# Node stage of a four-layer GNN kernel: inverse square roots by ScalarE's Sqrt and VectorE's reciprocal in place of GpSimd's power function

## The chip, the core and the metric

The kernel runs on one core of one Trainium2 chip. The metric is the device time of one execution in microseconds (us). Five engines work side by side and are tied by semaphores: PE (TensorE, matmul), DVE (VectorE), ACT (ScalarE), POOL (GpSimd), and SP, whose queue issues most of the DMAs. Each engine takes its own instructions strictly in order, so an instruction that waits holds up everything queued behind it on that engine.

## What is computed

The reference sends 50,000 nodes of 160 features (64 scalars and 32 vectors of three components) through four graph layers with 25,000 edges. Each layer gathers nodes along edges, multiplies, sums per node, and ends in a node stage: a linear map of the node's own row, the sum of its messages, and a normalisation over the 160 features.

```
_layernorm(x):  m = mean(x); v = var(x);  return (x - m) / sqrt(v + eps)
x = _layernorm(x + L0(x)); x = _layernorm(x + L1(x))
x = _layernorm(x + L2(x)); x = _layernorm(x + L3(x))
L2 begins with  s = s - mean(s);  s = s * rsqrt(mean(s*s) + EPS);  v = v * rsqrt(mean(v*v) + EPS)
```

The change is in the node stage of layer 1. That stage computes its own normalisation and also two factors per node that layer 2 needs first: those of the scalar part and of the vector part of the normalised row. So three variances per node go through a power of minus one half.

## The kernel before

The program is a sequence of phases with barriers between them: an edge phase and a node phase per layer, with a few more. The node phase of layer 1 is `node_phase_1` (L778). It walks over 98 chunks of 512 nodes (128 partitions x 4 nodes, T = 4). Chunks are taken in pairs (even, odd) wherever the normalisation is concerned: the statistics of eight nodes per partition are joined at once, 49 pairs in all.

Every engine runs the same software pipeline (`node_pipeline`, L170): at step m it calls its own list of functions, each with a lag, so that a function of lag 2 works on chunk m - 2. The order of the list is the order of the engine's queue.

- **SP**: `load` (lag 0) brings the node rows `xr` and the summed messages `ar`; `store` (lag 10) writes `xn`.
- **PE**: `turn_rows` (lag 0) transposes the chunk into `pta`, `ptb` (L873, L876); `skip` (lag 1) adds three matmuls per node group into `pk` (L885 to L887). `skip` waits for `g`, for the copies `xta`, `xtb`, and for `sums` of two chunks before, which frees its half of `pk`.
- **ACT**: `copy_turned` (lag 0) copies the transposes to `xta`, `xtb` (L899, L901); `normalise` (lag 5) writes `xn` = y * rs + nr (L911).
- **DVE**: `sums` (lag 2) writes `y` (L929); `moments` (lag 2) takes statistics of `y` (L937, L938); `join` (lag 2, odd chunks only) is a row of 16 small instructions (L946 to L972) that ends in the three variances `vq` (128 x 24) and the negative mean `nm`.
- **POOL**: `factors` (lag 0) computes `cf` (L985) and `g` (L988), the messages times their factor; `g` of a chunk waits for `skip` of two chunks before. `deviation` (lag 3, odd chunks only) computes `rs` = `vq` to the power -0.5 (L997), `nr` = `nm` * `rs` (L1000), `root` = `vq` * `rs`, the deviation itself (L1001), and twice the two columns of `xn` for layer 2 (L1009).

In what follows S is `sums`, M `moments`, J `join`, and F `factors`; "pair time" is the time from the end of one J to the end of the next.

Of the kernel before, what the change touches and what calls it, by code (L numbers as in the profile page):

```python
# [19 lines left out]
ALU = mybir.AluOpType  # L20
ACT = mybir.ActivationFunctionType
AX = mybir.AxisListType

P = 128
# [5 lines left out]
XL = D + 2  # L30
# [139 lines left out]
def node_pipeline(eng, stages):  # L170
    pipeline(eng, NC + 1, 2 * RN, stages, RN)
# [606 lines left out]
def node_phase_1(nc, x, agg, xo, wt):  # L778

    with ExitStack() as ctx:  # L780
# [23 lines left out]
        vq = each(2, sb, "vq", [P, 3, 2 * T])  # L804
        nm = each(2, sb, "nm", [P, 2 * T])
        rs = each(2, sb, "rs", [P, 3, 2 * T])
        root = sb("root", [P, 2 * T])
        nr = each(2, sb, "nr", [P, 2 * T])
        xn = each(RN, sb, "xn", [P, T, XL])
        pta = each(2, ps, "pta", [P, B])  # L810
# [10 lines left out]
        st_ok = sem("st_ok")  # L821
        m_ok = sem("m_ok")
        ve_ok = sem("ve_ok")
        rs_ok = sem("rs_ok")
        nr_ok = sem("nr_ok")
        ln_ok = sem("ln_ok")
# [5 lines left out]
        def fence(eng):  # L832

            eng.sem_inc(turn, 1)
# [58 lines left out]
        @block.scalar  # L893
        def _(a):
            def copy_turned(c, r, k, parts):
                u = r % 2
                a.wait_ge(k_ps, due(c - 1))
                a.wait_ge(turned, 2 * c + 1)
                a.activation(xta[u][:], pta[u][:], ACT.Copy).then_inc(xt_ok, 1)  # L899
                a.wait_ge(turned, 2 * c + 2)  # L900
                a.activation(xtb[u][:], ptb[u][:], ACT.Copy).then_inc(xt_ok, 1)  # L901

            def normalise(c, r, k, parts):

                v = r // 2 % 2
                n = (r % 2) * T
                a.wait_ge(rs_ok, 2 * (RN // 2 * k + r // 2) + 1)
                a.wait_ge(nr_ok, RN // 2 * k + r // 2 + 1)
                a.wait_ge(stored[r], 16 * k)
                for t in range(T):  # L910
                    a.activation(xn[r][:, t, 0:D], y[r % R][:, t, :], ACT.Identity, bias=nr[v][:, n + t:n + t + 1], scale=rs[v][:, 0, n + t:n + t + 1]).then_inc(xn_ok, 1)  # L911

            node_pipeline(a, ((0, copy_turned), (5, normalise)))

        @block.vector
        def _(v):
            for _ in range(LEAD):
                fence(v)
            v.tensor_scalar(wt("na_1"), wt("na_1"), 3072.0 / 8.0, None, ALU.mult).then_inc(folded, 1)
            v.tensor_scalar(wt("nb_1"), wt("nb_1"), 3072.0 * 32.0 ** -0.5, None, ALU.mult).then_inc(folded, 1)  # L920
            v.tensor_scalar(a3[:], wt("attr"), 1.0 / 3072.0, None, ALU.mult).then_inc(folded, 1)
            v.wait_ge(folded, 3)

            def sums(c, r, k, parts):
                u = r % 2
                v.wait_ge(k_ps, c + 1)
                v.wait_ge(xn_ok, due(T * (c - 3)))
                for t in range(T):
                    v.scalar_tensor_tensor(y[r % R][:, t, :], pk[u][:, t, 0:D], a3[:, bass.ds(c * T + t, 1)], xr[r][:, t, 0:D], ALU.mult, ALU.add).then_inc(y_ok, 1)  # L929

            def moments(c, r, k, parts):
                n = (r % 2) * T
                s = st[r // 2 % 2]
                v.wait_ge(m_ok, due(NM * (RN // 2 * k + r // 2 - 1)))
                for t in range(T):
                    v.wait_ge(y_ok, T * c + t + 1)
                    v.bn_stats(s[:, n + t, 0, :], y[r % R][:, t, 0:S0]).then_inc(st_ok, 1)  # L937
                    v.bn_stats(s[:, n + t, 1, :], y[r % R][:, t, S0:D]).then_inc(st_ok, 1)  # L938

            def join(p, h, k, r):  # L940

                s = st[h]
                q = vq[h]
                v.wait_ge(st_ok, 4 * T * (p + 1))
                v.wait_ge(m_ok, NM * p)
                v.tensor_tensor(gap[:], s[:, :, :, 1], s[:, :, :, 4], ALU.subtract).then_inc(m_ok, 1)  # L946
                v.tensor_tensor(both[:], s[:, :, :, 1], s[:, :, :, 4], ALU.add).then_inc(m_ok, 1)
                v.tensor_tensor(spread[:], s[:, :, :, 2], s[:, :, :, 5], ALU.add).then_inc(m_ok, 1)
                v.wait_ge(m_ok, NM * p + 1)
                v.scalar_tensor_tensor(gap[:], gap[:], 0.25, gap[:], ALU.mult, ALU.mult).then_inc(m_ok, 1)  # L950
                v.wait_ge(m_ok, NM * p + 2)
                v.tensor_tensor(off[:], both[:, :, 0], both[:, :, 1], ALU.subtract).then_inc(m_ok, 1)
                v.tensor_scalar(half[:], both[:, :, 1], -0.5, None, ALU.mult).then_inc(m_ok, 1)
                v.wait_ge(m_ok, NM * p + 4)
                v.scalar_tensor_tensor(part[:, 0], spread[:, :, 0], 1.0 / S0, gap[:, :, 0], ALU.mult, ALU.add).then_inc(m_ok, 1)
                v.scalar_tensor_tensor(part[:, 1], spread[:, :, 1], 1.0 / V3, gap[:, :, 1], ALU.mult, ALU.add).then_inc(m_ok, 1)
                v.wait_ge(m_ok, NM * p + 5)
                v.scalar_tensor_tensor(off2[:], off[:], 0.25, off[:], ALU.mult, ALU.mult).then_inc(m_ok, 1)
                v.wait_ge(m_ok, NM * p + 8)
                v.scalar_tensor_tensor(mix[:], part[:, 1], 1.5, part[:, 0], ALU.mult, ALU.add).then_inc(m_ok, 1)  # L960
                v.wait_ge(m_ok, NM * p + 9)
                v.scalar_tensor_tensor(third[:], off2[:], 0.16, part[:, 1], ALU.mult, ALU.add).then_inc(m_ok, 1)
                v.wait_ge(m_ok, NM * p + 10)
                v.scalar_tensor_tensor(mix[:], off2[:], 0.6, mix[:], ALU.mult, ALU.add).then_inc(m_ok, 1)
                v.wait_ge(ln_ok, due(2 * (p - 1)))
                v.wait_ge(nr_ok, due(p - 1))
                v.wait_ge(m_ok, NM * p + 12)
                v.tensor_scalar(q[:, 0], mix[:], 0.4, EPS, ALU.mult, ALU.add).then_inc(ve_ok, 1)
                v.scalar_tensor_tensor(nm[h][:], off[:], -0.2, half[:], ALU.mult, ALU.add).then_inc(ve_ok, 1)
                v.wait_ge(ve_ok, 4 * p + 1)  # L970
                v.scalar_tensor_tensor(q[:, 1], q[:, 0], EPS, part[:, 0], ALU.mult, ALU.add).then_inc(ve_ok, 1)
                v.scalar_tensor_tensor(q[:, 2], q[:, 0], EPS, third[:], ALU.mult, ALU.add).then_inc(ve_ok, 1)  # L972
                v.wait_ge(ve_ok, 4 * p + 4)

            node_pipeline(v, ((2, sums), (2, moments), (2, pairs(join))))

        @block.gpsimd
        def _(pool):
            def factors(c, r, k, parts):
                u = r % 2  # L980
                pool.wait_ge(loaded[r], 32 * (k + 1))
                fence(pool)
                pool.wait_ge(k_ps, due(c - 1))
                fence(pool)
                pool.tensor_tensor(cf[u][:], ar[r][:, :, 0], wt("attr")[:, bass.ds(c * T, T)], ALU.mult).then_inc(cf_ok, 1)  # L985
                pool.wait_ge(cf_ok, c + 1)
                fence(pool)
                pool.tensor_tensor(g[u][:], ar[r][:, :, 1:XW], cf[u][:].unsqueeze(2).to_broadcast([P, T, D]), ALU.mult).then_inc(g_ok, 1)  # L988

            def deviation(p, h, k, r):  # L990
                pool.wait_ge(xn_ok, due(2 * T * (p - 1)))
                fence(pool)
                pool.wait_ge(ln_ok, 2 * p)
                fence(pool)
                pool.wait_ge(ve_ok, 4 * (p + 1))
                fence(pool)
                pool.tensor_tensor(rs[h][:], vq[h][:], wt("mhalfn")[:, 0:6 * T].rearrange("p (a t) -> p a t", a=3), ALU.pow).then_inc(rs_ok, 1)  # L997
                pool.wait_ge(rs_ok, 2 * p + 1)
                fence(pool)
                pool.tensor_tensor(nr[h][:], nm[h][:], rs[h][:, 0], ALU.mult).then_inc(nr_ok, 1)  # L1000
                pool.tensor_tensor(root[:], vq[h][:, 0], rs[h][:, 0], ALU.mult).then_inc(rs_ok, 1)  # L1001
                pool.wait_ge(rs_ok, 2 * p + 2)
                fence(pool)
                for b in range(2):
                    n = slice(b * T, (b + 1) * T)
                    to = r - 1 + b
                    pool.wait_ge(stored[to], 16 * k)
                    fence(pool)
                    pool.tensor_tensor(xn[to][:, :, D:XL].rearrange("p t a -> p a t"), rs[h][:, 1:3, n], root[:, n].unsqueeze(1).to_broadcast([P, 2, T]), ALU.mult).then_inc(ln_ok, 1)  # L1009

            node_pipeline(pool, ((0, factors), (3, pairs(deviation))))

# [1792 lines left out]
```

## Time and profile before

| | us |
|---|---|
| median of 3 runs | 5967.41 (5965.01 to 5969.28) |
| the profiled execution | 5982.25 |
| its span in the profile | 5980.2 |
| busy: PE, DVE, POOL, ACT | 5114.8, 4250.9, 3990.3, 3126.6 |
| node stage of layer 1, first to last J | 2087.4 to 2504.4 |

Busy time is the union of an engine's instructions; PE's is modelled, so a busy PE isn't PE at its peak. A row of the timeline gives start, duration, engine, line, operation, output and inputs, and in brackets how long the engine had been idle and which instruction ended that. "x4" merges four instructions in a row.

### The profile page before, as it was taken

Reading aid. Unit: us, or ns where it says so; the run is one execution under the profiler, and the core shown is the slowest. Engines: PE = TensorE matmul, PEld = TensorE weight load, DVE = VectorE, ACT = ScalarE, POOL = GpSimd, SP = SyncE. Lnnn points to the kernel's source line nnn. Section 1 sums busy time; section 2 is a strip of 40 time slices with the busy share of each in tenths; the row PEclk is TensorE's granted clock in tenths of the full one; section 3 lists DMA queues with packets and bytes.
Section 4 is the critical chain, followed back from the end, with each engine's and each line's share of the span. In section 5 each row is a group of like instructions: output and inputs, shape, how many; then the busy total and the mean of one; then the engine's idle time right before and its main releaser. Section 6 shows DMA issues by size and latency. Waiting matters only on the chain. (4 is left out here: it accounts for less than half of the span.)

```text
span 5980.2 us, 127047 instructions
## 1 busy us (share of the span) xinstructions
PE 5114.8 (86%) x29580; PEld 3940.7 (66%) x29580; DVE 4250.9 (71%) x14434; ACT 3126.6 (52%) x6748; POOL 3990.3 (67%) x4641
## 2 busy tenths in 40 slices
PE   8888887887999788699988888859999989999676
PEld 6555556774655588667766666648888867777565
DVE  3577666884554388778876777648888877777688
ACT  5333335763444266545544444337777754444688
POOL 8677776775888688877733554556666658887455
PEclk9888897777999899899997777779999999999899
DMA  8578776773666566455543333323333325554676
GB/s 319 140 120 118 115 112 202 214 215 92 134 126 133 137 226 226 160 152 168 168 145 79 91 89 87 82 75 112 114 109 112 113 89 86 87 86 71 222 256 214
DMA packets 547952, 836.61 MB, mean 140 GB/s; under 512 B 200219, under 2 KB 298611, under 8 KB 544435
## 3 DMA queue, kind: packets, MB, share of 16 engines
q1 hardware_dynamic: 397235, 666.53, 36.1%
q0 software_dynamic: 150528, 167.91, 17.2%
q8 instruction: 75, 1.23, 0.1%
q14 instruction: 114, 0.93, 0.1%
HBM read 463.62 MB, written 369.33 MB: 139 GB/s over the span
## 5 line engine op out<-in xcount | busy, mean ns | idle before, releaser
L340 POOL DMA_INDIRECT agg<-summed,cidx x392 | 634.7, 1619 | 217.5 <-issue 109.1
L1161 POOL DMA_INDIRECT xg<-x,gidx x588 | 606.3, 1031 | 219.1 <-issue 167.6
L423 DVE TENSOR_TENSOR pr<-pf,ws 128x512 f32<-128x512 f32 x196 | 135.4, 691 | 478.7 <-ACT ws L464 273.7
L1172 POOL DMA_INDIRECT agg<-summed,cidx x196 | 318.5, 1625 | 77.5 <-issue 57.3
L1821 POOL DMA_INDIRECT old_a<-agg,cidx_a x196 | 188.3, 960 | 259.1 <-DMA agg<-new_a,cidx_a 109.5
L1827 POOL DMA_INDIRECT agg<-new_a,cidx_a x196 | 194.2, 991 | 239.8 <-DVE new_a L1923 182.4
L1336 ACT ACTIVATE ob<-po 128x416 f32<-128x416 f32 (+1 forms) x392 | 197.8, 504 | 293.9 <-PE po L1413 158.2
L539 PEld LDWEIGHTS pc<-ob,same 128*128 128x128 f32 x1960 | 279.3, 194 | 85.5 <-issue 85.5
L539 PE MATMUL pc<-ob,same 128*128 128x161 f32 x1960 | 303.0, 310 | 7.6 <-ACT summed L477 7.6
L517 PE MATMUL ph<-hs,wsb 64*128 64x512 f32 x392 | 236.1, 684 | 85.1 <-ACT ws L464 82.4
L1399 PE MATMUL ph<-esT,wsb 128*128 128x512 f32 x588 | 303.4, 598 | 2.3 <-DMA trow<-in_src_r 2.3
L1867 DVE TENSOR_REDUCE top_a<-pm_a 128x8 f32<-128x1024 f32 x196 | 238.6, 1220 | 64.4 <-PE pm_a L2001 64.1
L1322 ACT ACTIVATE ws<-ph 128x512 f32<-128x512 f32 x294 | 176.9, 602 | 171.8 <-PE ph L1399 167.6
L1270 DVE TENSOR_TENSOR pr<-pf,ws 128x512 f32<-128x512 f32 (+1 forms) x245 | 168.2, 687 | 137.8 <-PE pf L1387 107.9
L2561 POOL TENSOR_TENSOR rsa_n<-var_n,wsb 128x8 f32<-128x8 f32 x98 | 160.4, 1637 | 145.5 <-DVE var_n L2494 145.5
L2113 PE MATMUL pk_n<-wsb,xta_n 128*128 128x96 f32 x784 | 161.2, 288 | 106.6 <-ACT xtb_n L2128 106.5
L510 PE MATMUL pf<-ts,wsb 128*128 128x512 f32 x392 | 239.0, 694 | 8.4 <-ACT ts L450 7.8
L645 PE MATMUL pk_n<-wsb,xta_n 128*128 128x64 f32 x784 | 175.2, 313 | 81.1 <-DVE y_n L700 79.9
L325 POOL DMA_INDIRECT xg<-in_x,gidx x196 | 201.8, 1030 | 62.9 <-issue 60.2
L325 POOL DMA_INDIRECT xg<-x,gidx x196 | 196.7, 1003 | 63.9 <-issue 61.5
L1970 ACT ACTIVATE share_a<-gap_a 128x32 f32<-128x32 f32 x98 | 22.5, 229 | 399.1 <-DVE gap_a L1907 399.1
L885 PE MATMUL pk_n<-g_n,wsb 128*128 128x160 f32 x784 | 183.9, 316 | 48.8 <-POOL g_n L988 47.6
(365 smaller groups left out, 17910.1 us busy)
## 6 DMA issues: line engine op xcount, KB each, us to landing
ar_n<-agg SPq DMA_DIRECT2D x194, 322.0 KB
agg<-zero SPq DMA_DIRECT2D x50, 768.0 KB
ar_n<-agg SPq DMA_DIRECT2D x97, 384.0 KB
agg<-zero SPq DMA_DIRECT2D x50, 704.0 KB
ar_n<-agg SPq DMA_DIRECT2D x97, 352.0 KB
agg<-zero_h SPq DMA_DIRECT2D x25, 1288.0 KB, 5.4
agg<-zero SPq DMA_DIRECT2D x50, 644.0 KB
x<-xn_n SPq DMA_DIRECT2D x97, 324.0 KB, 2.8
```

The source lines that it names most:

```text
L325: pool.indirect_dma_start(xg[r][:, t, :], None, x, bass.IndirectOffsetOnAxis(ap=gidx[r][:, t:t + 1], axis=0)).then_inc(gathered[r], 16)
L340: pool.indirect_dma_start(agg, bass.IndirectOffsetOnAxis(ap=cidx[r][:, t:t + 1], axis=0), summed[u][:, t, :], None, compute_op=ALU.add).th ...
L510: pe.matmul(pf[:], wt(f"f{g + 1}_{l}"), ts[r % 2][:, g, :], start=True, stop=True).then_inc(f_ps, 1)
L517: pe.matmul(ph[:], wt(f"w{g + 1}_{l}"), hs[NH - 1][:], start=True, stop=True).then_inc(w_ps, 1)
L539: last = pe.matmul(pc[:, t, 0:W], same[u][:, s, t * P:(t + 1) * P], ob[u][:, s, 32:32 + W], start=(s == t), stop=(s == T - 1))
L1161: pool.indirect_dma_start(xg[s][r][:, t, 0:XR], None, x, bass.IndirectOffsetOnAxis(ap=gidx[s][r][:, t:t + 1], axis=0)).then_inc(gathered[r ...
L1172: pool.indirect_dma_start(agg, bass.IndirectOffsetOnAxis(ap=cidx[r][:, t:t + 1], axis=0), summed[u][:, t, :], None, compute_op=ALU.add).th ...
L1336: a.activation(ob[u][:, t, :], po[:, t % 2, 0:TW], ACT.Copy).then_inc(ob_ok, 1)
L1399: pe.matmul(ph[:, (r + g) % 2 if l == 2 else 0], wt(f"w{g + 1}_{l}"), esT[r][:], start=True, stop=True).then_inc(w_ps, 1)
L1821: pool.indirect_dma_start(old[r][:, t, 0:W], None, table, bass.IndirectOffsetOnAxis(ap=cidx[r][:, t:t + 1], axis=0)).then_inc(old_in[t // ...
L1827: pool.indirect_dma_start(table, bass.IndirectOffsetOnAxis(ap=cidx[r][:, t:t + 1], axis=0), new[r % 2][:, t, :], None).then_inc(sent, 16)
L1867: v.tensor_reduce(top[u][:, t, 0:H], pm[t % 2][:], AX.X, ALU.max).then_inc(top_ok, 1)
```

## The change

In `deviation` on POOL the power (L997) and `root` (L1001) go. ACT takes the square roots of the three variances (`sd`, 128 x 24, double buffered) in a new `deviation` that stands first in its list, with lag 3. DVE takes their reciprocals in a new function `inverse`, also lag 3, between `sums` and `moments`. POOL keeps `nr` and the two columns of `xn`, which now use `sd` in place of `root`.

```
 ACT, new, first in the list:
+    def deviation(p, h, k, r):
+        a.wait_ge(ve_ok, 4 * (p + 1))
+        a.wait_ge(ln_ok, due(2 * (p - 1)))
+        a.activation(sd[h][:], vq[h][:], ACT.Sqrt).then_inc(sd_ok, 1)
-    node_pipeline(a, ((0, copy_turned), (5, normalise)))
+    node_pipeline(a, ((3, pairs(deviation)), (0, copy_turned), (5, normalise)))
 DVE:
+    def inverse(p, h, k, r):
+        v.wait_ge(sd_ok, p + 1)
+        v.wait_ge(xn_ok, due(2 * T * (p - 1)))
+        v.wait_ge(ln_ok, due(2 * (p - 1)))
+        v.wait_ge(nr_ok, due(p - 1))
+        v.reciprocal(rs[h][:], sd[h][:]).then_inc(rs_ok, 1)
-    node_pipeline(v, ((2, sums), (2, moments), (2, pairs(join))))
+    node_pipeline(v, ((2, sums), (3, pairs(inverse)), (2, moments), (2, pairs(join))))
 POOL, deviation:
-    pool.wait_ge(ve_ok, 4 * (p + 1))
-    pool.tensor_tensor(rs[h][:], vq[h][:], wt("mhalfn")..., ALU.pow).then_inc(rs_ok, 1)
-    pool.wait_ge(rs_ok, 2 * p + 1)
+    pool.wait_ge(rs_ok, p + 1)
     pool.tensor_tensor(nr[h][:], nm[h][:], rs[h][:, 0], ALU.mult).then_inc(nr_ok, 1)
-    pool.tensor_tensor(root[:], vq[h][:, 0], rs[h][:, 0], ALU.mult).then_inc(rs_ok, 1)
-    pool.wait_ge(rs_ok, 2 * p + 2)
```

**ACT, after the first chunks of the stage.** Before, the queue holds only copies (`xta`, `xtb`) and normalisations (`xn`):

```order
L911 ACTIVATE xn2_n1<-y2_n1,nr1_n1,rs1_n1 128x160 x4
L899 ACTIVATE xta0_n1<-pta0_n1 128x512
L901 ACTIVATE xtb0_n1<-ptb0_n1 128x512
L911 ACTIVATE xn3_n1<-y3_n1,nr1_n1,rs1_n1 128x160 x4
L899 ACTIVATE xta1_n1<-pta1_n1 128x512
```

Now, at the same place, with the line numbers of the changed kernel:

```order
L912 ACTIVATE xn2_n1<-y2_n1,nr1_n1,rs1_n1 128x160 x4
L917 ACTIVATE sd0_n1<-vq0_n1 128x24
L900 ACTIVATE xta0_n1<-pta0_n1 128x512
L902 ACTIVATE xtb0_n1<-ptb0_n1 128x512
L912 ACTIVATE xn3_n1<-y3_n1,nr1_n1,rs1_n1 128x160 x4
L900 ACTIVATE xta1_n1<-pta1_n1 128x512
```

The square root stands ahead of the next two copies. One ACT_TABLE_LOAD stands ahead of the first square root of the stage and none ahead of the others.

**DVE, from the end of J to the next M.** Before:

```order
L969 SCALAR_TENSOR_TENSOR nm1_n1<-off_n1,half_n1 128x8
L971 SCALAR_TENSOR_TENSOR vq1_n1<-vq1_n1,part_n1 128x8
L972 SCALAR_TENSOR_TENSOR vq1_n1<-vq1_n1,third_n1 128x8
L929 SCALAR_TENSOR_TENSOR y0_n1<-pk0_n1,a3_n1,xr4_n1 128x160 x4
L937 BN_STATS st0_n1<-y0_n1 128x6
```

Now:

```order
L975 SCALAR_TENSOR_TENSOR nm1_n1<-off_n1,half_n1 128x8
L977 SCALAR_TENSOR_TENSOR vq1_n1<-vq1_n1,part_n1 128x8
L978 SCALAR_TENSOR_TENSOR vq1_n1<-vq1_n1,third_n1 128x8
L935 SCALAR_TENSOR_TENSOR y0_n1<-pk0_n1,a3_n1,xr4_n1 128x160 x4
L986 RECIPROCAL rs1_n1<-sd1_n1 128x24
L943 BN_STATS st0_n1<-y0_n1 128x6
```

The reciprocal comes after S of the next even chunk, whose work lies between J and it.

**POOL, one pair.** Before:

```order
L988 TENSOR_TENSOR g0_n1<-ar4_n1,cf0_n1 128x640
L997 TENSOR_TENSOR rs0_n1<-vq0_n1,wsb 128x24
L1000 TENSOR_TENSOR nr0_n1<-nm0_n1,rs0_n1 128x8
L1001 TENSOR_TENSOR root_n1<-vq0_n1,rs0_n1 128x8
L1009 TENSOR_TENSOR xn0_n1<-rs0_n1,root_n1 128x2x4
```

Now:

```order
L998 TENSOR_TENSOR cf0_n1<-ar4_n1,wsb 128x4
L1001 TENSOR_TENSOR g0_n1<-ar4_n1,cf0_n1 128x640
L1008 TENSOR_TENSOR nr0_n1<-nm0_n1,rs0_n1 128x8
L1014 TENSOR_TENSOR xn0_n1<-rs0_n1,sd0_n1 128x2x4
L1014 TENSOR_TENSOR xn1_n1<-rs0_n1,sd0_n1 128x2x4
```

Two instructions per pair are gone, and `nr` now waits for DVE with the next `cf` and `g` queued behind it.

## Rows read from the trace of the kernel before

**Rows 1.** Busy by stretch: us, PE, PEld, DVE, ACT, POOL, granted clock, DMA share, GB/s

```profile
930.00:1380.00 450.00, 353.79 (x2287) 334.10 (x2286) 361.70 (x1552) 311.21 (x870) 313.03 (x1061) 0.78 0.66 203
...
2350.00:2400.00 50.00, 44.91 (x378) 43.75 (x377) 42.58 (x239) 30.37 (x68) 44.73 (x52) 1.00 0.71 233
5650.00:5700.00 50.00, 34.90 (x286) 32.21 (x286) 44.32 (x145) 43.84 (x110) 25.73 (x49) 0.99 0.74 253
```

**Rows 2.** Groups of POOL by line, 2093 to 2512: busy us, mean ns, idle before

```profile
L997 POOL TENSOR_TENSOR rs_n<-vq_n,wsb 128x24 f32<-128x24 f32 x48 | 199.8, 4163 | 2.3 <-DVE vq_n L972 2.3
...
L1001 POOL TENSOR_TENSOR root_n<-vq_n,rs_n 128x8 f32<-128x8 f32 x49 | 11.7, 239 | 0.0
```

**Rows 3.** Waits, 2093 to 2512: us in total, times, longest

```profile
PE pk_n L885 <- POOL g_n L988: 47.6, 46, 1.7
```

**Rows 4.** Timeline of POOL over one pair

```profile
2219.55 4.16 POOL L997 TENSOR_TENSOR rs_n<-vq_n,wsb 128x24 f32<-128x24 f32 x1
...
2225.42 1.25 POOL L988 TENSOR_TENSOR g_n<-ar_n,cf_n 128x640 f32<-128x640 f32 x1 [0.18 <-POOL cf_n L985]
...
2228.22 4.16 POOL L997 TENSOR_TENSOR rs_n<-vq_n,wsb 128x24 f32<-128x24 f32 x1
```

**Rows 5.** Timeline of DVE over the same pair

```profile
2221.31 1.26 DVE L929 SCALAR_TENSOR_TENSOR y_n<-pk_n,a_n,xr_n 128x160 f32<-128x160 f32 x4 [0.46 <-PE pk_n L887]
2222.48 0.22 DVE L937 BATCH_NORM_STATS2 st_n<-y_n 128x6 f32<-128x64 f32 x1
...
2223.85 0.19 DVE L946 TENSOR_TENSOR gap_n<-st_n 128x16 f32<-128x16 f32 x1
...
2225.46 1.23 DVE L972 SCALAR_TENSOR_TENSOR vq_n<-vq_n,third_n 128x8 f32<-128x8 f32 x1
2227.01 1.26 DVE L929 SCALAR_TENSOR_TENSOR y_n<-pk_n,a_n,xr_n 128x160 f32<-128x160 f32 x4 [0.32 <-DVE vq_n L972]
```

**Rows 6.** Two lines of DVE: min/median/max ns, first and last start

```profile
L972 DVE SCALAR_TENSOR_TENSOR vq_n<-vq_n,third_n x49: 151/161/1240, 2087.4 to 2504.4; 128x8 f32<-128x8 f32 x49
...
L929 DVE SCALAR_TENSOR_TENSOR y_n<-pk_n,a_n,xr_n x392: 369/376/386, 2079.7 to 2501.3; 128x160 f32<-128x160 f32 x196
```

**Rows 7.** Timeline of the stage's first chunks, before the first power

```profile
2080.11 0.60 ACT L899 ACTIVATE xta_n<-pta_n 128x512 f32<-128x512 f32 x1 [3.31 <-PE pta_n L873]
...
2080.28 0.44 PE L885 MATMUL pk_n<-g_n,wsb 128*128 128x160 f32 x2
...
2080.60 0.59 ACT L901 ACTIVATE xtb_n<-ptb_n 128x512 f32<-128x512 f32 x1
...
2083.13 0.60 PE L873 MATMUL pta_n<-wsb,xr_n 128*128 128x128 f32 x4
...
2083.85 1.25 POOL L988 TENSOR_TENSOR g_n<-ar_n,cf_n 128x640 f32<-128x640 f32 x1 [0.18 <-POOL cf_n L985]
...
2086.85 0.60 PE L873 MATMUL pta_n<-wsb,xr_n 128*128 128x128 f32 x4
```

**Rows 8.** Lines of other stages with like operations: min/median/max ns

```profile
L2466 DVE RECIPROCAL den_n<-den_n x98: 352/353/355, 3961.2 to 4844.0; 128x32 f32<-128x32 f32 x98
...
L667 ACT ACTIVATE ab_n<-th_n x98: 192/205/208, 923.0 to 1363.7; 128x4 f32<-128x4 f32 x98
...
L1970 ACT ACTIVATE share_a<-gap_a x98: 229/229/231, 3206.5 to 3944.0; 128x32 f32<-128x32 f32 x98
...
L2423 ACT ACT_TABLE_LOAD  x1: 1283/1283/1283, 3982.1 to 3982.1; - x1
```

**Rows 9.** Timeline in the node stage of layer 0

```profile
1102.73 1.26 DVE L700 SCALAR_TENSOR_TENSOR y_n<-pk_n,at_n,xr_n 128x160 f32<-128x160 f32 x4 [0.73 <-POOL cf_n L752]
...
1104.04 0.69 PE L645 MATMUL pk_n<-wsb,xta_n 128*128 128x64 f32 x2 [0.74 <-DVE y_n L700]
```

**Rows 10.** Timeline of the end of the stage

```profile
2504.43 0.16 DVE L972 SCALAR_TENSOR_TENSOR vq_n<-vq_n,third_n 128x8 f32<-128x8 f32 x1
...
2509.39 3.40 ACT L911 ACTIVATE xn_n<-y_n,nr_n,rs_n 128x160 f32<-128x160 f32 x8 [3.96 <-POOL rs_n L997]
```

More of the change, by code:

```diff
@@ L806, in node_phase_1 @@
         rs = each(2, sb, "rs", [P, 3, 2 * T])
-        root = sb("root", [P, 2 * T])
+        sd = each(2, sb, "sd", [P, 3, 2 * T])
         nr = each(2, sb, "nr", [P, 2 * T])
@@ L823, in node_phase_1 @@
         ve_ok = sem("ve_ok")
+        sd_ok = sem("sd_ok")
         rs_ok = sem("rs_ok")
@@ L906, in normalise @@
                 n = (r % 2) * T
-                a.wait_ge(rs_ok, 2 * (RN // 2 * k + r // 2) + 1)
+                a.wait_ge(rs_ok, RN // 2 * k + r // 2 + 1)
                 a.wait_ge(nr_ok, RN // 2 * k + r // 2 + 1)
@@ L992, in deviation @@
                 fence(pool)
-                pool.wait_ge(ln_ok, 2 * p)
-                fence(pool)
-                pool.wait_ge(ve_ok, 4 * (p + 1))
-                fence(pool)
-                pool.tensor_tensor(rs[h][:], vq[h][:], wt("mhalfn")[:, 0:6 * T].rearrange("p (a t) -> p a t", a=3), ALU.pow).then_inc(rs_ok, 1)
-                pool.wait_ge(rs_ok, 2 * p + 1)
+                pool.wait_ge(rs_ok, p + 1)
                 fence(pool)
                 pool.tensor_tensor(nr[h][:], nm[h][:], rs[h][:, 0], ALU.mult).then_inc(nr_ok, 1)
-                pool.tensor_tensor(root[:], vq[h][:, 0], rs[h][:, 0], ALU.mult).then_inc(rs_ok, 1)
-                pool.wait_ge(rs_ok, 2 * p + 2)
-                fence(pool)
                 for b in range(2):
@@ L1008, in deviation @@
                     fence(pool)
-                    pool.tensor_tensor(xn[to][:, :, D:XL].rearrange("p t a -> p a t"), rs[h][:, 1:3, n], root[:, n].unsqueeze(1).to_broadcast([P, 2, T]), ALU.mult).then_inc(ln_ok, 1)
+                    pool.tensor_tensor(xn[to][:, :, D:XL].rearrange("p t a -> p a t"), rs[h][:, 1:3, n], sd[h][:, 0, n].unsqueeze(1).to_broadcast([P, 2, T]), ALU.mult).then_inc(ln_ok, 1)
             node_pipeline(pool, ((0, factors), (3, pairs(deviation))))
```

## The prediction

> **What bounds the kernel now.** Only the node stage of layer 1 changes, so I read that stage and nothing of the rest. Busy time by stretch comes first: in 50 us of the steady part POOL is busy 44.73 us, PE 44.91, DVE 42.58, ACT 30.37, at a granted clock of 1.00, that is 2.4 GHz [rows 1]. Three engines look alike there, so the groups and the waits have to tell which one sets the pace. In POOL's groups one instruction per pair, the power, takes 4.163 us, 199.8 us in all, and it waited for its input only 2.3 us in all [rows 2]: when POOL reaches a power, its variances are long there. The table of waits says that PE stood still 46 times for `g`, 47.6 us in total [rows 3]. The timeline of POOL shows the cycle: power at 2219.55, next power at 2228.22, 8.67 us, with everything else of POOL in between and gaps of a few tenths [rows 4]. So POOL's queue is the bound, and PE, DVE and ACT wait for what POOL gives. From the first J to the last, 48 pair times, it is 2504.4 - 2087.4 = 417 us [rows 6], 8.69 us each. That is the number which the change moves.
>
> **What goes.** POOL loses the power, 4.16 us, and `root`, 0.24 us [rows 2], of every pair. What is left on it is about 4 us per pair. POOL stops being the bound, and the question is where the next one lies. It lies close.
>
> **PE alone.** Before the first power of the stage POOL isn't behind yet, and PE runs chunk on chunk: transposes begin at 2083.13 and again at 2086.85 [rows 7], 3.72 us per chunk, **7.44 us per pair**. Nothing in the change touches this.
>
> **DVE alone.** From rows 5: S to the first M instruction 1.17 us (2221.31 to 2222.48); M and the step to J 1.37 (to 2223.85); J itself 1.77, if no instruction of it is held up (its last begins at 2225.46 and has a median of 0.16 [rows 6]); from J's end to the next S 0.32; then S and M of the even chunk, 1.17 and 1.37. That is 7.17 us. New is the reciprocal, 128 x 24. No such row exists; a 128 x 32 one takes 0.353 us [rows 8], the 128 x 16 `gap` takes 0.19 [rows 5]. I take 0.30, near the upper end since it is the same operation. DVE alone: **7.47 us per pair**, as much as PE. Its waits for `sd` cost nothing as long as S (1.17 us) lies between J and the reciprocal, since the square root is done about 0.3 us after J.
>
> **ACT.** The square root costs between 0.205 us (128 x 4) and 0.229 (128 x 32) [rows 8]; I take 0.22. ACT is busy 30 of 50 us, so the work is hidden. The wait is what counts: the square root stands ahead of the copies, so these now come after J. From J's end: about 0.1 to start, 0.22, then both copies, 1.08 from the start of the first to the end of the second (2080.11 to 2081.19) [rows 7], 1.4 us. PE needs them for its next `skip`, but that also waits for S of the even chunk, which ends 0.32 + 1.26 = 1.58 us after J [rows 5]. The copies come 0.2 us earlier, and that S is their cover. If it were gone, PE would wait for the copies instead.
>
> The table load is 1.283 us [rows 8], once, ahead of the first square root. I count it in full, 1.3 us; the least is nothing, if it runs while ACT waits. The Trainium skill, page "ScalarE: Activation LUTs", section "Table sets: the hidden batching unit", asks to batch functions by table set and puts a load at about 2.7 us; by it the result would be 1.4 us later. The row with the duration decides. One load in the stage, as the order of the changed program has it, is no alternation of sets.
>
> **What DVE and POOL do to each other.** This decides the size. The last instruction of J takes 1.23 us where its median is 0.16 [rows 5, 6], and it ends at 2226.69, as the `g` that started 0.04 us before it ends (2225.42 + 1.25 = 2226.67) [rows 4]. The 392 instructions of S, in which only one large input lies in SBUF, stay between 369 and 386 ns [rows 6], though many run beside a `g`. So J's instructions, nearly all with two SBUF inputs, stand still until a `g` that is already running has ended. Today that delay is free, POOL being the bound. After the change it is on the path.
>
> Where does `g` fall then? Once DVE is at all late, PE waits for S of the even chunk, and all is fixed from the end of that S (time 0). PE starts `skip` 0.05 us later, as the row of layer 0 has it (1102.73 + 1.26 to 1104.04) [rows 9]. From the first matmul of `skip` to the `g` that its end releases it takes 3.57 us (2080.28 to 2083.85) [rows 7]. So `g` runs from 3.62 to 4.87. DVE would reach J at -0.09 + 0.30 + 1.37 + 1.17 + 1.37 = 4.12: inside that `g`. The first instruction of J is held until 4.89, the rest of J takes 1.58 more (2224.04 to 2225.62 unheld [rows 5]), then 0.32 and S, 1.26. The next S of an even chunk ends at 4.89 + 1.58 + 0.32 + 1.26 = 8.05. That is the new pair time, **8.05 us**: DVE's own 7.47 and a hold of 0.58. A small delay ahead of J, such as a normalisation that frees `y` late, is swallowed by the hold. The second `g` of a pair can't hold J: it is queued behind `nr`, which waits for the reciprocal, so it runs while DVE is in M and S.
>
> **The sum.** 48 pair times: 48 x (8.69 - 8.05) = 30.7 us less. The end of the stage: today J ends at 2504.59 and the last normalisation at 2512.79, 8.20 us [rows 10]. Then: 0.1 and 0.22 for the square root, half of 3.40 us for a chunk's normalisation that now stands behind it, 3.40 for the last two chunks, 5.4 us; 2.8 us less. Table load 1.3 us more. Together 32.2 us less. The profiled execution took 5982.25 us and would take 5950; the median of the runs shown is 14.8 us (0.25%) lower, 5967.4, and the forecast is 5967.4 - 32.2, about **5935 us**. DMA can carry it: the stage's 233 GB/s at a share of 0.71 become about 250, and layer 3's node stage moves 253 at 0.74 [rows 1].
>
> **Rivals.**
> *PE is the bound.* If J begins with every S on time, it ends just before the next `g` starts, and nothing is held; in the first chunks of the stage that is so. Then the pair time is 7.44 us: 60 us from the pairs and 1.5 from the ends, 5906 us. For it: PE's 3.72 us per chunk is seen. Against it: DVE's own sum, 7.47, is no shorter than PE's, so any lateness (the table load gives 1 us of it at the start) isn't made up, and once late, J meets `g`.
>
> *The hold is nearly a whole `g`.* If J reaches `g` early in its run, the hold is up to 1.25 us and the pair time 7.47 + 1.25 = 8.72: 1.4 us more from the pairs, 1.5 less from the ends, 5967 us, no change. For it: today's holds are of that length. Against it: it needs J 0.5 us earlier against `g` than the rows above put it.
>
> *PE's clock falls, and it gets slower.* In the node stage of layer 0, PE waits for DVE's `y` in nearly every chunk (0.74 us in the row shown), and the granted clock there is 0.78, against 1.00 here [rows 1, 9]. The change makes PE wait for DVE's `y` in this stage too, once per pair in place of the wait for `g`. At 0.78 PE alone would take 7.44 / 0.78 = 9.54 us per pair, 41 us more, 6007 us with the ends. It decides below a mean of 7.44 / 8.69 = 0.86. Against it: by the forecast PE's waits shrink from 1.2 us per pair to 0.6, so it is busier than now, and now the clock is 1.00.
>
> That each square root loads its table anew, 1.28 us each, is excluded: the changed program has one load in the stage.
>
> **How the numbers follow.** The forecast has 0.63, PE as the bound 0.20, the long hold 0.12, the clock 0.05. The forecast's own bounds: without any hold 7.47 us (59 + 1.5 less, 5907 us), and with all unseen steps (reciprocal at 0.35, waits and register instructions of the new functions at 0.06 us each) some 0.4 us longer, 8.45 us, 5955 us. The range from 5904 to 5955 takes in the forecast and PE as the bound. About 0.2% (12 us) is what a measurement can tell from no change. Faster by more than that are the forecast, PE as the bound and a third of the long hold, 0.87; within it the rest of the long hold, 0.08; slower the clock, 0.05.
>
> **What would show it.** In the profile after: 48 pair times between J's first and last instruction of about 8.05 us; POOL's busy share in the stage near a half; PE's waits for `g` gone and waits for `y` in their place; J's *first* instruction long (some 0.8 us) instead of its last; a reciprocal near 0.3 us and no idle time before it. Pair times of 7.44 with no long J would mean PE as the bound. Long instructions in J of 1.2 us would mean the long hold. A clock under 0.9 in the stage would mean the third rival. The forecast is wrong if DVE idles for `sd`, or if PE waits for the copies rather than for `y`.

## The result, and the profile after

| | before | after |
|---|---|---|
| median, us | 5966.21 (4 runs, 5953.64 to 5969.28) | 6088.77 (4 runs, 6080.89 to 6095.82) |
| profiled execution, us | 5982.25 | 6095.82 |

The ratio is 1.0208, with a 95% interval from 1.0194 to 1.0222. The kernel is 123 us slower where 32 us less was forecast, and the time lies outside the range. Both halves of that have to be found: what became of the gain, and where the loss comes from.

In the profiled executions the span grew from 5980.2 to 6093.9 us, by 113.7 us. Of that, 163.0 us more lie in layer 2's node stage and 24.6 us less in layer 1's, both shown below. Another 22.1 us less lie ahead of layer 1's node stage, in code that is the same in both kernels: its first transpose starts at 2071.3 us before and at 2049.2 us after. `b_tail41`, a run of the kernel before with increments added behind that place (below), has it at 2046.6, so these 22 us are a difference between executions and no gain of the change.

**The stage that was changed did gain.** Busy time by stretch of the kernel after, to be held against the middle row of [rows 1]:

```profile
2300.00:2350.00 50.00, 45.60 (x381) 44.21 (x381) 44.69 (x247) 32.57 (x79) 20.13 (x43) 1.00 0.71 238
```

POOL fell from 44.73 to 20.13 us of 50, and the clock kept at 1.00. Single lines of the kernel after, as in [rows 6] and [rows 8] (min/median/max ns, first and last start):

```profile
L978 DVE SCALAR_TENSOR_TENSOR vq_n<-vq_n,third_n x49: 154/159/163, 2066.1 to 2460.7; 128x8 f32<-128x8 f32 x49
...
L952 DVE TENSOR_TENSOR gap_n<-st_n x49: 185/1052/1089, 2064.5 to 2459.1; 128x16 f32<-128x16 f32 x49
...
L986 DVE RECIPROCAL rs_n<-sd_n x49: 289/293/303, 2067.5 to 2461.2; 128x24 f32<-128x24 f32 x49
...
L917 ACT ACTIVATE sd_n<-vq_n x49: 222/223/225, 2066.3 to 2460.9; 128x24 f32<-128x24 f32 x49
L917 ACT ACT_TABLE_LOAD  x1: 1283/1283/1283, 2063.7 to 2063.7; - x1
```

The first two rows matter most. From first to last J it is now (2460.7 - 2066.1) / 48 = 8.22 us per pair; it was 8.69. And the long instruction of J has changed its place: J's last one stays between 154 and 163 ns, J's first one has a median of 1052 ns (but a least of 185: it isn't held in every pair, see the last part). The waits of the stage (us in total, times, longest):

```profile
POOL nr_n L1008 <- DVE rs_n L986: 150.9, 48, 4.8
ACT sd_n L917 <- DVE vq_n L978: 129.0, 49, 3.1
...
PE pk_n L886 <- DVE y_n L935: 25.7, 38, 1.1
```

PE's 47.6 us for `g` [rows 3] are gone and 25.7 us for `y` stand in their place. From the stage's first transpose to the first 128x512 matmul of the edge phase behind it, it takes 442.0 us (2049.2 to 2491.2), before 466.6 (2071.3 to 2537.9): 24.6 us gained.

**The loss is in code that nobody touched.** One line of PE in the node stage of layer 2, first of the kernel before and then of the kernel after:

```profile
L2369 PE MATMUL pf_n<-hts_n,f1s_n x392: 592/592/1167, 3980.7 to 4868.8; 128*128 128x512 f32 x196
```

```profile
L2374 PE MATMUL pf_n<-hts_n,f1s_n x392: 592/592/1167, 3933.2 to 4984.3; 128*128 128x512 f32 x196
```

From first to last start it took 888.1 us, and now 1051.1: 163 us more for the same 392 matmuls. The waits of DVE in that stage name one that the kernel before does not have. Before, the longest sum was:

```profile
DVE hat_n L2508 <- POOL rsa_n L2564: 51.7, 97, 2.0
```

After, the list begins with:

```profile
DVE y_n L2522 <- issue: 107.6, 21, 5.5
DVE hat_n L2513 <- POOL rsa_n L2569: 38.7, 76, 2.0
```

"issue" means that DVE waited for nothing that the profile shows. It did so 21 times, and DVE's loop in this stage has 22 rounds of four chunks, hence 21 jumps back to its head; `y_n` is the head's first work. The timeline of DVE at one of them:

```profile
4233.90 0.85 DVE L2513 TENSOR_TENSOR hat_n<-x_n,rsa_n 128x384 f32<-128x384 f32 x1 [0.55 <-POOL rsa_n L2569]
4239.85 1.26 DVE L2522 SCALAR_TENSOR_TENSOR y_n<-pk_n,wsb,xx_n 128x160 f32<-128x160 f32 x4 [5.10 <-issue]
```

`hat` ends a round and `y` begins the next one, 5.10 us later. In the same stretch a queue with the name "instruction" moves more. DMA of the stage before, and after:

```profile
q14 instruction: 11, 0.09, 0.0%
```

```profile
q14 instruction: 115, 0.94, 0.2%
```

It is 104 packets more, 5 per jump back, of some 8 KB each. So at each jump back instructions are being fetched that were at hand before. What that does to PE shows in busy time by stretch of the stage, before and after, and in the first of PE's waits there, a wait that the list of the kernel before doesn't have:

```profile
3980.00:4880.00 900.00, 886.23 (x6025) 733.05 (x6024) 767.58 (x3115) 693.35 (x1650) 572.21 (x676) 1.00 0.32 107
```

```profile
3932.00:4990.00 1058.00, 962.93 (x6016) 777.13 (x6016) 765.99 (x3096) 692.92 (x1646) 569.65 (x673) 0.91 0.27 92
```

```profile
PE pk_n L2351 <- DVE y_n L2522: 90.7, 21, 4.7
```

PE idles 95 us instead of 14, and its busy time for the same work rises by 77 us, at a granted clock of 0.91 in place of 1.00. The clock falls where PE has stood for `y`. Around the jump back shown above, in stretches of 5 us:

```profile
4230.00:4235.00 5.00, 5.00 (x36) 4.19 (x34) 3.85 (x14) 4.01 (x10) 2.17 (x5) 1.00 0.59 206
4235.00:4240.00 5.00, 1.27 (x10) 0.90 (x9) 0.15 (x1) 2.82 (x7) 2.76 (x3) 0.80 0.06 24
4240.00:4245.00 5.00, 4.42 (x17) 3.91 (x18) 3.77 (x18) 0.04 (x1) 1.22 (x2) 0.50 0.57 185
...
4250.00:4255.00 5.00, 5.00 (x47) 5.00 (x45) 4.05 (x15) 3.33 (x10) 2.86 (x3) 1.00 0.00 0
```

PE is busy 1.27 us of the second stretch; in the third the granted clock is 0.50, that is 1.2 GHz, and in the last it is 1.00 again.

### The profile page after: what moved, and what is told of

It is laid out like the page before. It is cut to its first block and busy times, and to the rows that moved or that the text cites. A ratio compares the mean times of both kernels' runs of the same rounds, so it can differ in the third digit from the quotient of the medians.

```text
span 6093.9 us, 126869 instructions
## 1 busy us (share of the span) xinstructions
PE 5181.4 (85%) x29532; PEld 3984.4 (65%) x29580; DVE 4261.3 (70%) x14483; ACT 3131.5 (51%) x6798; POOL 3778.0 (62%) x4543
## 5 line engine op out<-in xcount | busy, mean ns | idle before, releaser
L2351 PE MATMUL pk_n<-wsb,atb_n 128*128 128x96 f32 x784 | 180.2, 316 | 91.4 <-DVE y_n L2522 90.7
L2374 PE MATMUL pf_n<-hts_n,f1s_n 128*128 128x512 f32 x392 | 229.1, 714 | 0.8 <-ACT htv_n L2422 0.8
```

Of the source, the lines that this page charges most:

```text
L2374: pe.matmul(pf[g][:], f1s[:, g * P:(g + 1) * P], hts[:], start=True, stop=True).then_inc(f_ps, 1)
```

## The theories and the experiments

The change made DVE's program 41 instructions longer (5992 to 6033 in the compiled programs, waits and increments counted), all of them ahead of the loop of layer 2's node stage. Theory 1 says that this shift alone moved the loop to a bad place. Theory 2 says that the changed instructions themselves do something lasting: the square roots' table, the buffers' addresses, the timing. Theory 3 says that the stage differs from execution to execution.

The means is an instruction that does nothing for the result: `fence(v)` increments a semaphore that nobody waits for. The kernel before has eight of them at the start of DVE's program in layer 1's node stage (`LEAD = 8`). "n later" says by how many DVE instructions the loop of layer 2's node stage starts later than in the kernel before.

**Shifted back, shifted alone.** The edit of `a_tail215` on the changed kernel, and of `b_tail41` on the kernel before:

```
     node_pipeline(v, ((2, sums), (3, pairs(inverse)), (2, moments), (2, pairs(join))))
+    for _ in range(215):
+        fence(v)
 and
     node_pipeline(v, ((2, sums), (2, moments), (2, pairs(join))))
+    for _ in range(41):
+        fence(v)
```

> The changed kernel with 215 semaphore increments added on DVE behind its last instruction of the node stage of layer 1. DVE's program had become 41 instructions longer by the change (5992 to 6033, all of them ahead of the loop of layer 2's node stage); with 215 more, the loops of all later stages are shifted by 256 against the kernel before. Theory 1 (the place of DVE's code: the loop of layer 2's node stage has lost its first instructions at each jump back): the stage is back from 1051 us to about 888 us, the 21 idle times of 5 us ahead of y_n are gone, the time is the 5966 us of before less the 25 us that layer 1's stage gained, 5941 us, up to 10 us more for the 215 instructions themselves. Theory 2 (an effect of the changed instructions that lasts: the square roots' table, the buffers' addresses, the timing): the stage stays at 1051 us, the time at 6089 to 6100 us. Theory 3 (it differs from execution to execution): the stage has either length in this kernel's runs and in those of the kernel before.

> The kernel before, its power still on POOL, with 41 semaphore increments on DVE at the same place, so that the loops of the later stages lie where they lie in the changed kernel. Theory 1: the node stage of layer 2 takes 1051 us in place of 888, with 21 idle times of 5 us ahead of y_n; the time is 6089 + 25 = 6114 us (6100 to 6130). Theory 2: nothing happens, 5966 us. Theory 3: either, without rule.

The kernel before was run again beside each group of runs, and the ratios are to these: 5953.06 us beside `a_tail215`, `b_tail41`, `a_lead0` and `a_tail64`, 5958.06 us beside `a_lead4`, `a_tail4`, `a_tail23` and `a64_late_g`, and 5963.02 us beside `b_longer`, `a_lead3` and `a_tail1`.

Measured: `a_tail215` 5947.35 us, ratio to before 0.9987 (0.9978 to 0.9997). `b_tail41` 6109.0 us, ratio 1.0265 (1.024 to 1.0289). The waits of DVE in layer 2's node stage of `b_tail41`, a kernel that still has its power on POOL:

```profile
DVE y_n L2519 <- issue: 97.4, 19, 5.9
```

It is the same wait at the same place (the other two of the 21 are put down to ACT, 9.7 us), and the list of `a_tail215` has none. Theories 2 and 3 fall: the loss comes without the change and goes while the change stays.

**How far the bad place reaches.** In the changed kernel I shifted the loop by other amounts: `LEAD` at 0, 3 or 4 in place of 8, or 64, 23, 4 or 1 increments at the place of the 215.

> The changed kernel without the 8 semaphore increments at the start of DVE's program in the node stage of layer 1, so that DVE's loops of this stage and of all later ones lie 8 instructions earlier than in the changed kernel, 33 later than before (the first one 10 later). Theory 1 gives one of two results and nothing between: the stalls are there in full (21 of 5 us, 1051 us for the stage, 6089 us) or gone (888 us, 5941 us); which, tells how far the bad place reaches. Theory 2: 6089 us.

> The changed kernel with 64 semaphore increments behind DVE's last instruction of the node stage of layer 1: the later loops lie 64 further than in the changed kernel, 105 further than before. Theory 1: all or nothing again, 6089 or 5941 us, by the reach of the bad place; another stage's loop may have come to a bad place instead, to be seen by idle times of some 5 us, one per jump back, with no releaser. Theory 2: 6089 us.

> The changed kernel with 4 semaphore increments in place of 8 at the start of DVE's program in the node stage of layer 1: the loop of layer 2's node stage lies 37 instructions later than in the kernel before. Known so far: 0, 33, 105 and 256 later the loop runs without idle time at its head, 41 later it stands 5 us at each of 21 jumps back. Narrow reading of theory 1 (the loop of 262 instructions fits into two blocks of 256 from all but some 6 starts, and 41 is one of them): at most one of 37 and 45 is bad as well; 6085 us with 21 idle times where it is, 5940 us where not. Broad reading (any start from some limit on is bad, over tens of positions): 37 or 45 or both are bad, and 64 too.

> The changed kernel with 4 semaphore increments behind DVE's last instruction of the node stage of layer 1: the loop of layer 2's node stage lies 45 later than in the kernel before. Narrow reading: at most one of 37 and 45 is bad; 5940 us with no idle time at the loop's head, or 6085 us with 21 of 5 us. Broad reading: 45 is bad, 6085 us.

> The same with 23: the loop lies 64 later than in the kernel before. Narrow reading: 5940 us, no idle time at the loop's head. Broad reading: 6085 us, 21 idle times of 5 us.

> The changed kernel with 3 semaphore increments in place of 8 at the start of DVE's program in layer 1's node stage: the loop of layer 2's node stage lies 36 later than in the kernel before (37 and 41 are bad, 33 and 45 good). Narrow reading, 262 instructions in blocks of 256: five starts in a row reach into a third block, so that 37 to 41 would be all of them and 36 is good, 5940 us; a sixth would show that the loop takes one instruction more than counted, and then either 36 or 42 is bad, 6085 us, but not both. Broad reading: 36 and 42 may both be bad.

> The changed kernel with one semaphore increment behind DVE's last instruction of layer 1's node stage: the loop of layer 2's node stage lies 42 later than in the kernel before, one instruction beyond the changed kernel. Narrow reading: good, 5940 us, against 6089 us for one instruction fewer; bad only if 36 is good. Theory 2 (a lasting effect of the changed instructions): 6089 us.

All runs in the order of the shift; "stage" is from the first to the last start of the matmul line shown above:

| kernel | n later | loop, instructions | stage, us | time, us |
|---|---|---|---|---|
| before | 0 | 262 | 888.1 | 5966.21 |
| `b_longer` (below) | 24 | 278 | 992.5 | 6069.01 |
| `a_lead0` | 33 | 262 | 896.0 | 5939.4 |
| `a_lead3` | 36 | 262 | 893.2 | 5946.73 (one run) |
| `a_lead4` | 37 | 262 | 1056.1 | 6088.64 (one run) |
| after | 41 | 262 | 1051.1 | 6088.77 |
| `b_tail41` | 41 | 262 | 1042.2 | 6109.0 |
| `a_tail1` | 42 | 262 | 889.5 | 5933.95 (one run) |
| `a_tail4` | 45 | 262 | 893.7 | 5939.38 (one run) |
| `a_tail23` | 64 | 262 | 889.3 | 5932.15 (one run) |
| `a_tail64` | 105 | 262 | 893.4 | 5938.26 |
| `a64_late_g` (below) | 105 | 262 | 887.8 | 5896.16 |
| `a_tail215` | 256 | 262 | 890.0 | 5947.35 |

One instruction decides: 36 is good and 37 is bad, 41 is bad and 42 is good. (38 to 40 weren't tried.) No run of the loop of 262 lies between good and bad. Where in the loop the missing piece begins shows in the timeline of `a_lead4`, 4 instructions earlier than the changed kernel:

```profile
4232.08 0.38 DVE L2522 SCALAR_TENSOR_TENSOR y_n<-pk_n,wsb,xx_n 128x160 f32<-128x160 f32 x1 [3.63 <-ACT xn_n L2447]
4234.11 0.97 DVE L2522 SCALAR_TENSOR_TENSOR y_n<-pk_n,wsb,xx_n 128x160 f32<-128x160 f32 x3 [1.64 <-issue]
```

The stall is now cut in two: 3.63 us ahead of the first `y` (put down to ACT, whose work came last by the profile), and 1.64 us behind it. A break between the first `y` and the second would do just that, with one piece of code fetched ahead of it and another behind it; in the changed kernel the same break would lie ahead of all four. In the compiled loop the first `y` is the fifth instruction and the second the seventh. So the break lies 5 or 6 instructions behind the start of this loop, that is 42 or 43 behind the place where the loop of the kernel before starts.

The Trainium skill, page "Runtime: NRT & Kernel Launch", section "Instruction fetch mechanics", says that the instruction memory of such an engine has two lines of 256 instructions, filled in sequence, and that a taken jump to a place outside these two has to wait for a fetch. By that, as an estimate from its figures, a loop of 262 instructions reaches into a third block from 262 - 257 = 5 starts out of 256. The runs agree with its numbers: the five starts from 37 to 41 can be bad and their neighbours 36 and 42 are good, and 256 later is as good as 0.

**A longer loop.** The test is one that the counts of the table make without the Trainium skill: does a longer loop turn bad from a start that lies between two good ones? In the kernel before, four increments more per chunk in layer 2's node stage:

```
     v.wait_ge(st_ok, 10 * c + 4)
-    fence(v)
+    for _ in range(5):
+        fence(v)
```

> The kernel before, unchanged but for four more semaphore increments per chunk on DVE in the node stage of layer 2, ahead of the first aggregation. Its loop there grows from 262 to 278 instructions and starts 24 instructions later than in the kernel before; starts 0 and 33 later are good for a loop of 262. Theory 1, narrow reading (bad is a loop that reaches into a third block of 256; with 262 these are the 5 or 6 starts around 37 to 41 later, with 278 some 21 or 22, from about 20 to 41 later): 24 is now bad, 21 idle stretches of some 5 us, the stage at 1050 us and the time at 5955 + 160 = 6115 us, the 16 increments per round of the loop adding up to 17 us. Rival (certain addresses are bad whatever the loop's length): the stage stays at 888 to 905 us, the time at 5955 to 5972 us.

Measured: 6069.01 us, ratio 1.017 (1.0149 to 1.0191). The start 24 later, between the good ones 0 and 33, is bad for the loop of 278: the instruction queue moves 220 packets in the whole run, as in the changed kernel, and 114 in the kernel before. (The loop of 262 was not run from 24, nor the loop of 278 from a good start.) The stage takes 992.5 us, 104 us more than before; 160 were expected. Not all of the 104 us is fetching, as the added increments take time too: DVE's waits ahead of the first aggregation rise from 14.0 to 49.7 us. That the fetch costs less here shows in the timeline of DVE:

```profile
4218.86 1.26 DVE L2518 SCALAR_TENSOR_TENSOR y_n<-pk_n,wsb,xx_n 128x160 f32<-128x160 f32 x4 [2.51 <-POOL xx_n L2575]
4220.03 0.54 DVE L2522 BATCH_NORM_STATS2 st_n<-y_n 128x6 f32<-128x160 f32 x2
4221.03 0.55 DVE L2522 BATCH_NORM_STATS2 st_n<-y_n 128x6 f32<-128x160 f32 x2 [0.46 <-issue]
```

More of the loop's head lies ahead of the break here, so four `y` and two statistics run while the next piece comes, and only 0.46 us of its fetch is seen. The price of a jump back is no constant.

This also places the break a second time. In the compiled loop the second statistic is the 17th instruction and the third the 19th, so the break lies 17 or 18 instructions behind a start at 24, at 41 or 42. With the 42 or 43 of `a_lead4` that leaves 42, and 42 is also the first good start behind the bad ones. So the stalls of two loops point at one fixed place in DVE's program. Of the loops that begin ahead of it, the good ones leave at most 256 instructions behind it (256 at 36), the bad ones 257 at 37, 261 at 41, and 260 in `b_longer`.

**The hold of J.** The stage itself gained 24.6 us where 32.2 were forecast, and J's first instruction is the suspect. In `a64_late_g`, which is `a_tail64` with one wait more, POOL holds `g` of an even chunk back until the J that ran beside it has ended:

```
     pool.wait_ge(cf_ok, c + 1)
     fence(pool)
+    if r % 2 == 0:
+        pool.wait_ge(ve_ok, due(4 * (RN // 2 * k + r // 2 - 1)))
+        fence(pool)
     pool.tensor_tensor(g[u][:], ...)
```

> The changed kernel with 64 semaphore increments behind DVE's last instruction of the node stage of layer 1 (so without the stalls of layer 2), and on POOL g of an even chunk waits until the row of small instructions J has ended beside which it ran till now. The forecast's theory of the hold (J's first instruction stands still for 0.86 us, 1.05 in place of 0.19, until a running g ends, and this sets the pair time of 8.22 us): J's first instruction falls to 0.19 us; DVE then waits for ACT's normalisation, which stands behind square root and copies: from J's end 0.1 + 0.22 + 1.08 + 1.75 to the second S, 1.26, 1.37 and 1.77 to the next J's end, 7.55 us, PE alone 7.44; pair time 7.5 to 7.7, some 30 us less than with the 64 increments alone (5938 us): about 5908 us, ratio to the kernel before about 0.992. Rival (the long instruction is only a wait for something else that comes at that time, PE's end of skip or a DMA): J's first instruction stays long or its wait moves to the next one, and the pair time stays at 8.2 us or, g coming 2 us later, grows: 5938 us or more.

Measured: 5896.16 us, ratio to the kernel before 0.9898 (0.9882 to 0.9915), the fastest of all. J's first and last instruction, then busy time by stretch:

```profile
L952 DVE TENSOR_TENSOR gap_n<-st_n x49: 185/188/216, 2063.6 to 2421.8; 128x16 f32<-128x16 f32 x49
...
L978 DVE SCALAR_TENSOR_TENSOR vq_n<-vq_n,third_n x49: 157/159/163, 2065.2 to 2423.4; 128x8 f32<-128x8 f32 x49
```

```profile
2300.00:2350.00 50.00, 50.00 (x431) 49.98 (x430) 44.23 (x279) 35.97 (x86) 22.58 (x47) 1.00 0.79 265
```

The 1052 ns are 188 again, in all 49 pairs, so it was the running `g` that had held that instruction. The pair time is (2423.4 - 2065.2) / 48 = 7.46 us, and PE is busy in 50.00 of 50 us. A wait added on an engine with time to spare took 0.76 us per pair off the path where 0.5 to 0.7 were expected: the ring over ACT's normalisation, which I had put at 7.55 us, is shorter than that, and PE's own 7.44 us set the pace. The whole kernel is 42 us faster than `a_tail64`, where some 30 us were expected: 36 us from the pairs, and 5.6 us from layer 2's node stage (887.8 us against 893.4), which this edit doesn't touch.

## Why the prediction was wrong, step by step

**The step that failed** is its first sentence: "Only the node stage of layer 1 changes, so I read that stage and nothing of the rest." The 41 instructions were counted in time, as waits and register instructions of 0.06 us, and not in place. The sum has no term for the loops behind them, and one of these lost 163 us. The rival that ends on the slower side looked for the loss in the changed stage as well. In the changed stage the steps fared so:

- *POOL as the bound, the power as what goes*: right. POOL's share is halved, PE's waits for `g` are gone.
- *Reciprocal 0.30 us, square root 0.22 us, no wait for `sd`*: right, 293 and 223 ns; DVE waited for `sd` once, 0.3 us.
- *PE waits for `y`, not for the copies*: right, 25.7 us against 0.5 us.
- *Table load 1.3 us*: too much. It starts at 2063.7 and the first square root is released at 2066.3, so it lies in ACT's idle time and costs nothing. The Trainium skill, page "ScalarE: Activation LUTs", section "Table sets: the hidden batching unit", puts a load at about 2.7 us; the row of the load here has 1.283 us, and the measurement decides.
- *The hold, 0.58 us, and 8.05 us per pair*: the mechanism was right, shown by `a64_late_g`, but it wasn't there from the start, and then the size was off. In the first six pairs J meets no `g` and a pair takes 7.44 us. From the 11th J to the 46th, a pair takes 8.39 us in the mean (8.29 to 8.53). There J's first instruction is held in three pairs of four, by 1052 - 188 = 0.86 us, and in the fourth it is J's third, 1.25 us long. The 8.22 us are the mean of all 48 pairs.

The onset of the hold, then one of the pairs in which J's third instruction is held, in the timeline of DVE in the kernel after:

```profile
2101.74 0.19 DVE L952 TENSOR_TENSOR gap_n<-st_n 128x16 f32<-128x16 f32 x1
...
2109.18 0.19 DVE L952 TENSOR_TENSOR gap_n<-st_n 128x16 f32<-128x16 f32 x1
...
2118.58 1.23 DVE L975 SCALAR_TENSOR_TENSOR nm_n<-off_n,half_n 128x8 f32<-128x8 f32 x1
...
2126.05 1.23 DVE L958 TENSOR_TENSOR off_n<-both_n 128x8 f32<-128x8 f32 x1
...
2134.38 0.86 DVE L952 TENSOR_TENSOR gap_n<-st_n 128x16 f32<-128x16 f32 x1
...
2318.83 1.25 DVE L954 TENSOR_TENSOR spread_n<-st_n 128x16 f32<-128x16 f32 x1
```

The pair that begins at 2109.18 is the seventh and takes 7.75 us, in `a64_late_g` too; in the next three `g` meets J at an ever earlier instruction. What makes the seventh pair late isn't shown. It is the place where the 16 unrolled steps of the pipeline end and its loop begins.

The size can be read in the timeline of one pair, the kernel after, DVE, POOL and PE:

```profile
2301.96 1.05 DVE L952 TENSOR_TENSOR gap_n<-st_n 128x16 f32<-128x16 f32 x1
...
2304.88 1.26 DVE L935 SCALAR_TENSOR_TENSOR y_n<-pk_n,a_n,xr_n 128x160 f32<-128x160 f32 x4 [0.32 <-PE pk_n L888]
...
2301.72 1.25 POOL L1001 TENSOR_TENSOR g_n<-ar_n,cf_n 128x640 f32<-128x640 f32 x1 [0.18 <-POOL cf_n L998]
...
2310.03 1.25 POOL L1001 TENSOR_TENSOR g_n<-ar_n,cf_n 128x640 f32<-128x640 f32 x1 [0.18 <-POOL cf_n L998]
...
2306.28 0.53 PE L886 MATMUL pk_n<-g_n,wsb 128*128 128x160 f32 x2 [0.62 <-DVE y_n L935]
```

S ends at 2306.14, `skip` starts 0.14 us later (forecast 0.05), `g` comes 3.75 us after that (forecast 3.57), and from the end of `g` at 2302.97 to the end of S it takes 3.17 (forecast 3.18). With the 1.25 of `g` the pair shown has 8.31 us; the mean from the 11th J to the 46th is 8.39. Both terms that were too short had been taken from single rows of other stretches [rows 7, 9], and in this pair all of their error, 0.27 us, went into the hold, because this ring decides the pair time and DVE's own work does not.

The sum for the stage: 417.0 - 394.6 = 22.4 us from the 48 pairs and 2.2 from its ends, where 30.7 and 1.5 stood. Without the stall the time lies in the forecast's range: the changed kernel with a single increment more took 5933.95 us (one run), with 64 more 5938.26. That these lie so near 5935 is in part luck, as the kernel before was faster too beside them than the 5967.4 of the forecast: `a_tail64` gained 14.8 us by the medians, where 32.2 were forecast.

**The rivals.** PE as the bound came by itself in the first six pairs only, 7.44 us each. The lateness held against it, 1 us from the table load, did not come; another came at the seventh pair and was not made up. `a64_late_g` reached PE's pace for the whole stage: 7.46 us per pair against 7.44 from the first chunks [rows 7]. The long hold gives 1.25 us in single pairs, but its 8.72 us per pair did not come. The clock did not fall in the changed stage (1.00 from 2150 to 2440). It fell in layer 2's node stage, where PE stood waiting for `y` once per round.

**Open.** The stage gains some 25 us in the profiles, the whole of `a_tail64` by its interval (0.9961 to 0.998) only 12 to 23 us. Of the difference 5.3 us stand in the table, in layer 2's node stage (893.4 us against 888.1). Everything outside layer 1's node stage varies between the profiled executions, 5514 us of span in the kernel before and 5487 to 5503 us in the kernels with 23, 4, 1 or 64 increments and with `LEAD` at 3, so I can't say whether a few us more are lost elsewhere. Also open is why a running `g` holds an instruction of J; the runs show that it does.

## What to carry to other kernels

An edit changes the place of all later code on its engine, quiet instructions included. So compare every loop of the whole program after an edit, not just the stage that was edited; idle time put down to "issue" at a loop's head, once per jump back, together with more packets on an instruction queue, is the mark of a loop in a bad place, and one instruction that does nothing, ahead of it, can then be worth more than the edit, as it was here (6088.77 us without it, 5933.95 with it). Before a change is called bad, undo its shift and keep its work. Where a running instruction of one engine holds up another engine, look whether the one with time to spare can be told to wait.

## What the runs showed that was not expected

- A loop of 262 instructions on DVE is slowed by 18% of its stage (888.1 to 1051.1 us) by its place alone; with 278 instructions from another start it is 12% (992.5 us), the time of the added increments included.
- The table load of 1.283 us ran ahead of the wait of its square root, in the engine's idle time.
- A running `g` holds whichever instruction of J meets it: before, the last of J was held in some pairs (1240 ns at most [rows 6]), after, mostly the first (1052 ns) or the third (1.25 us), and with `g` moved behind J none of them.
